# A two-layer transformer kernel: the first layer's routed experts with weights stationary, copied for every 256 tokens, and the zero fill moved to the second layer

## The chip, the cores and the metric

The kernel runs on one core of a Trainium2 chip. The metric is the device time of one execution in microseconds, as the median of the timed runs. A core has five engines with a queue each: TensorE (matmuls; PE in the rows, and PEld for its weight loads), VectorE (DVE), ScalarE (ACT), GpSimd (POOL) and SyncE (SP), which here only issues DMAs. All DMAs of the core run on the same 16 DMA engines. A q behind an engine's name (SPq, PEq) is its sequencer, which issues DMAs and computes addresses.

## The reference, cut to what matters

Each of two layers does a modulated layer norm, an attention, and a modulated feed-forward part with routed experts. The change is in the feed-forward part of the first layer, with 4 x 1024 tokens of 256 numbers, two routed experts of which each token takes one, and a shared expert that every token takes:

```python
gate_scores = xf @ gate_w.T
top1 = jnp.argmax(jax.nn.softmax(gate_scores, axis=-1), axis=-1)
masked = xf[None] * one_hot(top1, 2).T[:, :, None]
h = jax.nn.relu(jnp.einsum('end,edh->enh', masked, w1) + b1[:, None, :])   # w1: [2, 256, 1024]
expert_out = jnp.einsum('enh,ehd->end', h, w2) + b2[:, None, :]            # w2: [2, 1024, 256]
shared = jax.nn.relu(xf @ sw1 + sb1) @ sw2 + sb2
return expert_out.sum(axis=0) + shared
```

The second layer has windowed attention, then a shared and 16 routed experts with 640 slots each; the slots lie in a DRAM buffer of 10240 rows of 258 numbers that must be zero before tokens are scattered into it.

## The kernel before

The first layer (`layer0`) goes in eight chunks of 4 x 128 tokens. In a chunk TensorE does attention, and the shared expert in eight steps of 128 hidden units: `up` (6 matmuls, weights `sw1` stationary, 512 tokens moving), then `hidden` on ScalarE (relu with bias, L569, and a copy rounded to the high part, L572), `lo` on VectorE (the remainder, L801) and `down` (12 matmuls, the hidden values stationary, 256 columns of `sw2` moving, L1055 to L1057). Every product of two numbers is made of three: high by high, high by low, low by high; that is why a product has three matmuls (`product3`, L243 to L245) and why each operand is split. GpSimd scatters the normed rows of each chunk into a DRAM buffer, `ffn_rows`, sorted by expert: one expert's rows from the bottom up, the other's from the top down, with rows of zeros between them. `n0` is the number of rows at the bottom; from it each engine works out the expert of a tile.

The routed experts follow the last chunk, in 33 tiles of 128 rows (`NTILE`). SyncE loads a tile (L424) and stores its result (L428); TensorE transposes the rows (`rows_in_`, L1134), ScalarE and VectorE split them into high and low parts (L647, L897). In `up2` (L1148) the tokens are stationary and the weights of the chosen expert move, 512 columns at a time, in 12 matmuls; VectorE adds the bias (`bias`, L905); TensorE transposes the 1024 hidden values back in eight steps (`turn2`, L1156); ScalarE and VectorE make relu and remainder (L652, L911); `down2` (L1166, L1167) takes 16 matmuls, 8 of 512 and 8 of 256 columns; VectorE adds the rows of constants (`out`, L918, L920). TensorE's order is written out by hand: `up2` of a tile, `down2` of the tile before, `turn2`, then the transposes of the tile after the next. At the fifth tile ScalarE issues one DMA that fills the second layer's slot buffer with zeros (L658, 10320 KB).

The second layer's attention starts with GpSimd, which gathers the routed results of each chunk from DRAM (L1318); VectorE adds the first two chunks (L1469, L1471), GpSimd the others (L1323, L1325). Then turns follow in which all engines work on two or three chunks at once; ScalarE's part ends with an add in turn 0 (L1462) and, from turn 2 on, with a copy (L1428).

## Time and profile before

| | us |
|---|---|
| median of 3 timed runs | 1383.61 (1383.32 to 1386.65) |
| the profiled execution | 1377.99 |
| its span, first to last instruction | 1376.3 |

| busy in the span | us | share |
|---|---|---|
| PE | 1190.9 | 87% |
| PEld | 1052.6 | 76% |
| DVE | 827.5 | 60% |
| ACT | 550.7 | 40% |
| POOL | 541.8 | 39% |

The profile is of one execution. Busy time of PE is made of durations that overlap: a matmul's row lasts until its result is out, while the next one starts earlier, so what a matmul costs is read from start to start. The first layer lasts to about 615 us, of which the routed experts have the stretch from 385 us on; the second layer's attention lasts to about 935 us.

### The profile page before, as it was taken

What the parts mean: (1) busy time and instruction counts of PE and PEld (TensorE: products, weight loads), DVE (VectorE), ACT (ScalarE), POOL (GpSimd) and SP (SyncE); (2) the same over time, 40 slices, a digit from 0 to 9 for tenths busy, and PEclk for the clock granted to TensorE, in tenths of its full rate; (3) what the DMA queues carried; (4) which work ended last, traced back from release to release, by engine and by line L of the source; (5) the groups of instructions that cost most, each with busy time, mean ns of one, the idle gap of its engine ahead of it and who ended that gap; (6) DMA issues with size and microseconds to landing.
All of it is one profiled execution on the core that took longest, in us unless ns stands there. A gap on an engine that the chain in (4) does not pass through costs nothing. (4 is left out here: it accounts for less than half of the span.)

```text
span 1376.3 us, 21014 instructions
## 1 busy us (share of the span) xinstructions
PE 1190.9 (87%) x7207; PEld 1052.6 (76%) x7208; DVE 827.5 (60%) x1719; ACT 550.7 (40%) x1012; POOL 541.8 (39%) x396
## 2 busy tenths in 40 slices
PE   4879999999999999973677887855999799999995
PEld 3668888888988888862566776644887799999995
DVE  1455776654545555545667888865555466666662
ACT  3335565453412211112254344423443455555552
POOL 2222334222200000006664324220566378888886
PEclk9869999999999999995887899966999899999998
DMA  7101110101109961113111000005454657666662
GB/s 261 31 18 37 39 47 17 47 16 28 35 20 161 168 103 39 39 45 109 32 31 47 16 15 25 22 16 170 162 176 146 169 148 174 164 165 158 148 118 39
DMA packets 107260, 116.99 MB, mean 85 GB/s; under 512 B 12574, under 2 KB 98046, under 8 KB 107058
## 3 DMA queue, kind: packets, MB, share of 16 engines
q1 hardware_dynamic: 63954, 70.94, 16.9%
q0 software_dynamic: 21552, 33.91, 11.1%
q10 hardware_dynamic: 21680, 11.16, 6.1%
q8 instruction: 45, 0.74, 0.2%
q14 instruction: 29, 0.24, 0.1%
HBM read 69.29 MB, written 46.55 MB: 84 GB/s over the span
## 5 line engine op out<-in xcount | busy, mean ns | idle before, releaser
L2277 POOL DMA_INDIRECT out<-expert_out,ew_idx x80 | 138.5, 1732 | 34.4 <-issue 20.7
L1318 POOL DMA_INDIRECT gathered<-ffn_out,slots x32 | 36.1, 1128 | 239.1 <-POOLq L251 227.6
L243 PE MATMUL X<-expert_hin,ew_h 128*128 128x320 f32 (+1 forms) x384 | 120.6, 314 | 2.4 <-DVE expert_hin L1880 1.7
L244 PE MATMUL X<-expert_hin,ew_h 128*128 128x320 f32 (+1 forms) x384 | 119.5, 311 | 0.0
L245 PE MATMUL X<-expert_hin,ew_l 128*128 128x320 f32 (+1 forms) x384 | 119.5, 311 | 0.0
L2286 POOL DMA_INDIRECT ew_gains<-batch_gates,ew_batch x80 | 92.2, 1153 | 43.9 <-issue 23.5
L652 ACT ACTIVATE f_parts<-X 128x512 fp32r<-128x512 f32 x66 | 35.9, 595 | 180.6 <-PE X L1156 180.6
L801 DVE TENSOR_TENSOR f_parts<-f_hid,f_parts 128x512 fp32r<-128x512 f32 x64 | 56.9, 890 | 75.4 <-ACT f_parts L572 75.3
L1148 PE MATMUL Y<-rw,f_hS 128*128 (+1 forms) x396 | 102.1, 408 | 0.0
L1166 PE MATMUL X<-rw,f_parts 128*128 (+1 forms) x264 | 94.8, 398 | 1.5 <-DVE f_parts L911 1.5
L2028 POOL DMA_INDIRECT expert_rows<-x,slot x64 | 66.6, 1041 | 56.1 <-DVE x L2138 36.4
L456 POOL DMA_INDIRECT ffn_rows<-b_h,slots x32 | 32.6, 1019 | 136.7 <-DVE slots L790 129.4
L1148 PEld LDWEIGHTS Y<-rw,f_hS 128*128 128x128 f32 x396 | 73.1, 191 | 15.5
L1055 PE MATMUL Y<-sw,f_parts 128*128 128x256 f32 x256 | 76.2, 298 | 0.0
L1056 PE MATMUL Y<-sw,f_parts 128*128 128x256 f32 x256 | 75.1, 294 | 0.0
L1057 PE MATMUL Y<-sw,f_parts 128*128 128x256 f32 x256 | 74.2, 290 | 0.0
L1167 PE MATMUL X<-rw,f_parts 128*128 (+1 forms) x264 | 74.1, 281 | 0.0
L569 ACT ACTIVATE f_hid<-Y,b 128x512 f32<-128x512 f32 x64 | 44.3, 692 | 73.7 <-PE Y L245 73.7
L243 PE MATMUL Y<-ew_dh,expert_acth 128*128 128x256 f32 (+1 forms) x240 | 70.4, 293 | 2.6 <-issue 2.6
L243 PEld LDWEIGHTS X<-expert_hin,ew_h 128*128 128x128 f32 (+1 forms) x384 | 69.7, 182 | 3.4 <-issue 3.1
L1863 ACT CAST expert_acth<-expert_act 128x640 fp32r<-128x640 f32 (+1 forms) x48 | 34.9, 728 | 88.3 <-DVE expert_act L1887 88.3
L244 PEld LDWEIGHTS X<-expert_hin,ew_h 128*128 128x128 f32 (+1 forms) x384 | 69.8, 182 | 0.0
(399 smaller groups left out, 3527.0 us busy)
## 6 DMA issues: line engine op xcount, KB each, us to landing
expert_rows<-a_mem ACTq DMA_DIRECT2D x1, 10320.0 KB, 85.9
ew_rows<-expert_rows SPq DMA_DIRECT2D x16, 645.0 KB, 4.5
ew_raw<-in_L_ffn_w_gate SPq DMA_DIRECT2D x16, 352.0 KB, 5.3
ew_raw<-in_L_ffn_w_up SPq DMA_DIRECT2D x16, 352.0 KB, 6.1
a_xn<-ffn_rows SPq DMA_DIRECT2D x33, 128.0 KB, 2.2
ffn_out<-f_hid SPq DMA_DIRECT2D x33, 128.0 KB, 1.7
staging<-in_L_ffn_w SPq DMA_DIRECT2D x8, 512.0 KB, 3.6
x_residual<-c_x SPq DMA_DIRECT2D x8, 512.0 KB, 2.9
```

The source lines that it names most:

```text
L243: pe.matmul(out, wh, xh, start=start, stop=False)
L244: pe.matmul(out, wh, xl, start=False, stop=False)
L245: return pe.matmul(out, wl, xh, start=False, stop=stop)
L1055: pe.matmul(o, hidh[:, q, bs[b]], w2[:, i, 0], start=i == 0 and b % 2 == 0, stop=False)
L1056: pe.matmul(o, hidh[:, q, bs[b]], w2[:, i, 1], start=False, stop=False)
L1057: ins = pe.matmul(o, hidl[:, q, bs[b]], w2[:, i, 0], start=False, stop=i == HT0 - 1 and b % 2 == 1)
L1148: ins = pe.matmul(Y[:, 2 * q + g], hsT[:, q, j, t_], rw1[:, bass.ds(e, 1), t_, hl, g * TOK:(g + 1) * TOK].rearrange("p o n -> p (o n)"), s ...
L1166: pe.matmul(X[:, 2], hid2[:, 0, h], rw2[:, bass.ds(e, 1), h].rearrange("p o i n -> p (o i n)"), start=h == 0, stop=False)
L1167: ins = pe.matmul(X[:, 2, D:2 * D], hid2[:, 1, h], rw2[:, bass.ds(e, 1), h, 0].rearrange("p o n -> p (o n)"), start=False, stop=h == HT0 - 1)
L2028: pool.indirect_dma_start(dram["rows"], bass.IndirectOffsetOnAxis(slot[:, kk, tt:tt + 1], 0), tiles[:, tt, :], None, bounds_check=SLOTS - ...
L2277: pool.indirect_dma_start(dram["out"], bass.IndirectOffsetOnAxis(idx[:, un.q, j:j + 1], 0), sw.out[:, un.q, j, :], None, compute_op=ALU.ad ...
L2286: pool.indirect_dma_start(gains[:, un.q, j, :], None, dram["gates"], bass.IndirectOffsetOnAxis(batch[:, un.q, j:j + 1], 0), bounds_check=B ...
```

## The change

The routed experts go in 17 pairs of tiles (256 rows, `NPAIR`) in place of 33 tiles. In `up2` the weights are now stationary and 256 tokens move, one step of 128 hidden units at a time, so the hidden values come out as `down2` needs them and `turn2` goes. A stationary operand has no address that is chosen at run time here; so SyncE copies the chosen expert's `w1` (2 MB, four DMAs of 512 KB) for every pair from `rw1` into one of two buffers, `now1`, for which the memory of the shared expert's `sw1` and `sw2` is used (`choose`). The bias, now one number per partition, goes into ScalarE's relu; VectorE picks the expert's column with a small copy per pair (`bias_of`). Steps of `up2` and `down2` alternate, `down2` two steps behind. In each round of SyncE's queue the row load for the pair after the next stands first, then the weight copies for the next pair, then the store of the pair before. Two scatters of zero rows take the place of one, a load of 1 MB of bias rows goes, and ScalarE makes one more small copy in the setup. The zero fill is in four parts now, issued by ScalarE at the ends of turns 0, 1 and 2 (two parts) of the second layer's attention, from a tile of zeros of its own that GpSimd sets before its first gather.

```diff
-S0 = (NT + 1) * P
-NTILE = NT + 1
+S0 = (NT + 2) * P
+NPAIR = (NT + 2) // 2
+ORDER = list(range(NPAIR))
...
+        W2 = 2 * P
+        hsT = hS[:].rearrange("p i t n -> p (i t n)").rearrange("p (q i t n) -> p q i t n", q=2, i=2, t=T2)
+        now1 = (w1, w2[:].rearrange("p h i n -> p (h i n)").rearrange("p (t i n) -> p t i n", t=T2, i=2))
...
-            sp.dma_start(b1rows[:], a["L0_ffn_b1"].rearrange("e h -> (e h)").partition_broadcast(P).rearrange("p (e h) -> p e h", e=2)).then_inc(tables_in, 16)
...
             def load(i):
-                reach(sp, pt_in, i - 3)
-                sp.dma_start(hr[:, i % 4], dram["ffn_rows"][i * P:(i + 1) * P]).then_inc(rows_in[i % 4], 16)
+                reach(sp, pt_in, i - 1)
+                sp.dma_start(hr[:, 2 * (i % 2):2 * (i % 2) + 2], slab("ffn_rows", i)).then_inc(rows_in[i % 2], 16)
...
+                sp.wait_ge(pv_y, i + 1)
+                sp.dma_start(slab("ffn_out", i), y2[:, i % 2]).then_inc(stored[i % 2], 16)
+            sp.wait_ge(endv, EV(0, "n0u"))
+            n0 = sp.value_load(n0u[0:1, 0:1], min_val=0, max_val=B * S)
+
+            def choose(i):
+                if i == 0:
+                    sp.wait_ge(ups, step(NC - 1, HT0 - 1))
+                elif i == 1:
+                    sp.wait_ge(downs, step(NC - 1, HT0 - 1))
+                else:
+                    sp.wait_ge(pt_up, HT0 * (i - 1))
+                e = n0 <= ORDER[i] * W2
+                for g in range(4):
+                    cols = slice(g * 2 * P, (g + 1) * 2 * P)
+                    sp.dma_start(now1[i % 2][:, :, :, cols].bitcast(F32), rw1[:, bass.ds(e, 1), :, :, cols].rearrange("p o t i n -> p (o t) i n").bitcast(F32)).then_inc(now_in[i % 2][g], 16)
+            load(0)
+            load(1)
+            choose(0)
+            for i in range(NPAIR):
+                if i + 2 < NPAIR:
+                    load(i + 2)
+                if i + 1 < NPAIR:
+                    choose(i + 1)
+                if i:
+                    store(i - 1)
+            store(NPAIR - 1)
+            sp.wait_ge(stored[0], 16 * ((NPAIR + 1) // 2))
+            sp.wait_ge(stored[1], 16 * (NPAIR // 2))
...
-                        pool.indirect_dma_start(dram["ffn_rows"], bass.IndirectOffsetOnAxis(zslot[:, 0:1], 0), zrow, None,
-                                                bounds_check=S0 - 1, oob_is_err=False).then_inc(zsent, 16)
+                        for g in range(2):
+                            pool.indirect_dma_start(dram["ffn_rows"], bass.IndirectOffsetOnAxis(zslot[:, g:g + 1], 0), zrow, None,
+                                                    bounds_check=S0 - 1, oob_is_err=False).then_inc(zsent, 16)
...
+            act.copy(b1e[:], X[:, 3, 8:24].rearrange("p (e h) -> p e h", e=2)).then_inc(sa, 1)
...
-            def hid_high(i):
-                act.wait_ge(pt_h, i + 1)
-                for g in range(2):
-                    act.activation(hid2[:, 0, 4 * g:4 * g + 4].rearrange("p h n -> p (h n)"), X[:, g], ACT.Relu).then_inc(pa_h, 1)
+                reach(act, pt_up, HT0 * (i - 1))
+                act.copy(hsT[:, i % 2, 0].rearrange("p t n -> p (t n)"), X[:, 3]).then_inc(pa_in, 1)
+
+            def hidden2(i, h):
+                n = HT0 * i + h
+                act.wait_ge(pt_up, n + 1)
+                if h == 0:
+                    act.wait_ge(pv_b, i + 1)
+                reach(act, pv_lo, n - 3)
+                act.activation(hid2[:, n % 4], Y[:, n % 3, 0:W2], ACT.Relu, bias=b1of[:, i % 2, h:h + 1]).then_inc(pa_h, 1)
+                reach(act, pt_down, n - 5)
+                act.wait_ge(pa_h, PH(n, "relu"))
+                act.copy(hidh2[:, n % 6], hid2[:, n % 4]).then_inc(pa_h, 1)
             in_high(0)
-            in_high(1)
-            for i in range(NTILE):
-                if i == 4:
-                    act.wait_ge(endv, EV(0, "zero"))
-                    act.dma_start(dram["rows"].rearrange("(p q) (i r) -> p (q i) r", p=P, i=2),
-                                  zeros.unsqueeze(1).to_broadcast([P, 2 * SLOTS // P, ROW // 2])).then_inc(zero_out, 16)
-                hid_high(i)
-                if i + 2 < NTILE:
-                    in_high(i + 2)
+            for i in range(NPAIR):
+                for h in range(HT0):
+                    hidden2(i, h)
+                    if h == 4 and i + 1 < NPAIR:
+                        in_high(i + 1)
 
...
-            def bias(i, e):
-                v.wait_ge(pt_up, i + 1)
-                reach(v, pt_h, i)
-                if i == 0:
-                    v.wait_ge(rp, NC)
-                v.tensor_tensor(V2, Y[:, 2 * (i % 2):2 * (i % 2) + 2].rearrange("p a n -> p (a n)"),
-                                b1rows[:, bass.ds(e, 1), :].rearrange("p o n -> p (o n)"), ALU.add).then_inc(pv_v, 1)
-
-            def hid_low(i):
-                for g in range(2):
-                    v.wait_ge(pa_h, 2 * i + g + 1)
-                    v.scalar_tensor_tensor(out=hid2[:, 1, 4 * g:4 * g + 4].rearrange("p h n -> p (h n)"), in0=X[:, g], scalar=0.0,
-                                           in1=hid2[:, 0, 4 * g:4 * g + 4].rearrange("p h n -> p (h n)").bitcast(F32),
-                                           op0=ALU.max, op1=ALU.subtract).then_inc(pv_h, 1)
+            def bias_of(i):
+                reach(v, pa_h, PH(HT0 * (i - 1) - 1, "relu"))
+                e = n0 <= ORDER[i] * W2
+                v.tensor_copy(b1of[:, i % 2], b1e[:, bass.ds(e, 1), :].rearrange("p o n -> p (o n)")).then_inc(pv_b, 1)
+                return e
+
+            def low2(i, h):
+                n = HT0 * i + h
+                v.wait_ge(pa_h, PH(n, "hi"))
+                v.tensor_tensor(hidl2[:, n % 6], hid2[:, n % 4], hidh2[:, n % 6].bitcast(F32), ALU.subtract).then_inc(pv_lo, 1)
 
             def out(i, e):
-                v.wait_ge(pt_down, i + 1)
+                v.wait_ge(pt_down, HT0 * (i + 1))
                 reach(v, stored[i % 2], 16 * (i // 2))
-                v.tensor_tensor(y2[:, i % 2], X[:, 2, 0:D], krow[:, bass.ds(e, 1), :].rearrange("p o n -> p (o n)"), ALU.add).then_inc(pv_y, 1)
-                v.wait_ge(pv_y, PY(i, "row"))
-                v.tensor_tensor(y2[:, i % 2], y2[:, i % 2], X[:, 2, D:2 * D], ALU.add).then_inc(pv_y, 1)
+                o = (X[:, 2] if i % 2 == 0 else Y[:, 3]).rearrange("p (k d) -> p k d", k=2)
+                v.tensor_tensor(y2[:, i % 2], o, krow[:, bass.ds(e, 1), :].to_broadcast([P, 2, D]), ALU.add).then_inc(pv_y, 1)
             in_low(0)
-            in_low(1)
             result(NC - 1)
+            v.wait_ge(sa, SA(0, "b1e"))
+            last, e = None, bias_of(0)
+            for i in range(NPAIR):
+                for h in range(HT0):
+                    low2(i, h)
+                    if h == 1 and i:
+                        if i == 1:
+                            v.wait_ge(rp, NC)
+                        out(i - 1, last)
+                    if h == 4 and i + 1 < NPAIR:
+                        in_low(i + 1)
                 last = e
-            out(NTILE - 1, last)
+                if i + 1 < NPAIR:
+                    e = bias_of(i + 1)
+            out(NPAIR - 1, last)
...
-            def up2(i, e):
-                pe.wait_ge(pv_in, i + 1)
-                reach(pe, pv_v, i - 1)
-                if i == 0:
+            def up2(i, h):
...
+                reach(pe, pa_h, PH(n - 3, "relu"))
+                q, cols = i % 2, slice(h * P, (h + 1) * P)
+                if h % 2 == 0:
+                    pe.wait_ge(now_in[q][h // 2], 16 * (i // 2 + 1))
+                of = lambda t_, j: now1[q][:, t_, j, cols]
                 for t_ in range(T2):
-                    for j, hl in ((0, 0), (0, 1), (1, 0)):
-                        for g in range(2):
-                            ins = pe.matmul(Y[:, 2 * q + g], hsT[:, q, j, t_], rw1[:, bass.ds(e, 1), t_, hl, g * TOK:(g + 1) * TOK].rearrange("p o n -> p (o n)"),
-                                            start=t_ == 0 and j == 0 and hl == 0, stop=t_ == T2 - 1 and j == 1)
+                    ins = product3(pe, Y[:, n % 3, 0:W2], of(t_, 0), of(t_, 1), hsT[:, q, 0, t_], hsT[:, q, 1, t_], t_ == 0, t_ == T2 - 1)
                 ins.then_inc(pt_up, 1)
 
-            def turn2(i):
-                pe.wait_ge(pv_v, i + 1)
-                reach(pe, pv_h, 2 * i)
-                for h in range(HT0):
-                    ins = pe.transpose(X[:, h // 4, (h % 4) * P:(h % 4 + 1) * P], V2[:, h * P:(h + 1) * P], ident[:])
-                ins.then_inc(pt_h, 1)
-
-            def down2(i, e):
-                reach(pe, pv_y, PY(i - 1, "out"))
-                if i == 0:
-                    pe.wait_ge(krow_v, KV(0, "row1"))
-                for h in range(HT0):
-                    if h % 4 == 0:
-                        pe.wait_ge(pv_h, 2 * i + h // 4 + 1)
-                    pe.matmul(X[:, 2], hid2[:, 0, h], rw2[:, bass.ds(e, 1), h].rearrange("p o i n -> p (o i n)"), start=h == 0, stop=False)
-                    ins = pe.matmul(X[:, 2, D:2 * D], hid2[:, 1, h], rw2[:, bass.ds(e, 1), h, 0].rearrange("p o n -> p (o n)"), start=False, stop=h == HT0 - 1)
+            def down2(i, h, e):
+                n = HT0 * i + h
+                pe.wait_ge(pv_lo, n + 1)
+                if h == 0:
+                    reach(pe, pv_y, i - 1)
+                    if i == 0:
+                        pe.wait_ge(krow_v, KV(0, "row1"))
+                o = X[:, 2] if i % 2 == 0 else Y[:, 3]
+                of = lambda j: rw2[:, bass.ds(e, 1), h, j].rearrange("p o n -> p (o n)")
+                for k_ in range(2):
+                    ok, tk = o[:, k_ * D:(k_ + 1) * D], slice(k_ * P, (k_ + 1) * P)
+                    pe.matmul(ok, hidh2[:, n % 6, tk], of(0), start=h == 0 and k_ == 0, stop=False)
+                    pe.matmul(ok, hidh2[:, n % 6, tk], of(1), start=False, stop=False)
+                    ins = pe.matmul(ok, hidl2[:, n % 6, tk], of(0), start=False, stop=h == HT0 - 1 and k_ == 1)
                 ins.then_inc(pt_down, 1)
 
             rows_in_(0)
             down(NC - 1, HT0 - 2)
-            rows_in_(1)
             down(NC - 1, HT0 - 1)
             n0 = pe.value_load(n0u[0:1, 0:1], min_val=0, max_val=B * S)
             last = None
-            for i in range(NTILE):
-                e = n0 <= i * P
-                up2(i, e)
-                if i:
-                    down2(i - 1, last)
-                turn2(i)
-                if i + 2 < NTILE:
-                    rows_in_(i + 2)
+            for i in range(NPAIR):
+                e = n0 <= ORDER[i] * W2
+                for h in range(HT0):
+                    up2(i, h)
+                    if h >= 2:
+                        down2(i, h - 2, e)
+                    elif i:
+                        down2(i - 1, HT0 - 2 + h, last)
+                    if h == 2 and i + 1 < NPAIR:
+                        rows_in_(i + 1)
                 last = e
-            down2(NTILE - 1, last)
+            for h in (HT0 - 2, HT0 - 1):
+                down2(NPAIR - 1, h, last)
...
+            sp.wait_ge(zero_out, 16 * 4)
...
+            pool.memset(zeros[:], 0.0).then_inc(zero_in, 1)
...
+            def clear(i):
+                act.dma_start(dram["rows"][i * SLOTS // 4:(i + 1) * SLOTS // 4].rearrange("(p q) (i r) -> p (q i) r", p=P, i=2),
+                              zeros[:].unsqueeze(1).to_broadcast([P, SLOTS // 2 // P, ROW // 2])).then_inc(zero_out, 16)
...
+                if isinstance(c, int) and c < 3:
+                    clear(c)
+                    if c == 2:
+                        clear(3)
```

## Rows read from the trace of the kernel before

**Rows 1.** Windows: us, PE PEld DVE ACT POOL busy (count), clock, DMA share, GB/s.
```profile
340.00:378.00 38.00, 38.00 (x263) 35.00 (x262) 19.58 (x46) 17.69 (x29) 8.67 (x7) 1.00 0.09 32
460.00:480.00 20.00, 20.00 (x115) 17.25 (x114) 10.88 (x19) 4.05 (x9) 0.00 (x0) 1.00 1.23 164
```

**Rows 2.** Timeline of one tile, TensorE: start, us, engine, line, operation.
```profile
469.64 0.40 PE L1166 MATMUL X<-rw,f_parts 128*128 x1
...
472.47 1.03 PE L1156 MATMUL X<-ident,f_gated 128*128 128x128 f32 x8
...
473.34 0.38 PE L1134 MATMUL X<-ident,a_xn 128*128 128x128 f32 x2
...
476.37 0.40 PE L1166 MATMUL X<-rw,f_parts 128*128 x1
```

**Rows 3.** Timeline of one step of the shared experts.
```profile
377.45 0.28 PE L1055 MATMUL Y<-sw,f_parts 128*128 128x256 f32 x1
...
377.65 0.69 ACT L569 ACTIVATE f_hid<-Y,b 128x512 f32<-128x512 f32 x1 [1.42 <-PE Y L245]
...
378.43 0.62 ACT L572 CAST f_parts<-f_hid 128x512 fp32r<-128x512 f32 x1
...
378.87 0.40 PE L243 MATMUL Y<-f_hS,sw 128*128 128x512 f32 x1
...
379.08 0.69 DVE L801 TENSOR_TENSOR f_parts<-f_hid,f_parts 128x512 fp32r<-128x512 f32 x1 [2.12 <-ACT f_parts L572]
```

**Rows 4.** One line, 400 to 405 us: address registers in TensorE's queue, ns.
```profile
L1166 PEldq ALU_OP  x8: 32/32/32, 401.0 to 401.9; - x8
```

**Rows 5.** Groups by shape, 385 to 612 us: busy us, mean ns.
```profile
L897 DVE TENSOR_TENSOR f_hS<-X,f_hS 128x256 fp32r<-128x256 f32 x31 | 12.8, 414 | 0.0
...
L647 ACT CAST f_hS<-X 128x256 fp32r<-128x256 f32 x31 | 11.8, 381 | 0.0
```

**Rows 6.** Windows while two SBUF copies run, columns as in group 1.
```profile
937.00:938.00 1.00, 0.00 (x0) 0.00 (x0) 1.00 (x2) 0.45 (x2) 0.00 (x0) 0.50 1.02 335
938.00:939.00 1.00, 0.00 (x0) 0.00 (x0) 0.60 (x2) 0.00 (x0) 0.00 (x0) 0.50 1.01 339
```

**Rows 7.** Tile view of those two copies: issue ns, time to landing.
```profile
L1969 SPq DMA_DIRECT2D sw_rows<-x x2: 624/689/754, 935.1 to 935.9; - x2
...
DMA to landing us min/median/max: 3.9/4.2/4.5
```

**Rows 8.** DMA issue of the zero fill; row loads landing beside it.
```profile
expert_rows<-a_mem ACTq DMA_DIRECT2D x1, 10320.0 KB, 85.9
...
DMA to landing us min/median/max: 1.9/10.6/12.1
```

**Rows 9.** Timeline of the stage's start.
```profile
380.03 0.40 PE L245 MATMUL Y<-f_hS,sw 128*128 128x512 f32 x1
...
385.07 1.10 PE L1148 MATMUL Y<-rw,f_hS 128*128 x4
...
385.27 1.22 DVE L808 TENSOR_TENSOR f_gated<-Y,gbrow 128x1024 f32<-128x1024 f32 x1 [0.59 <-PE Y L1057]
```

**Rows 10.** Timeline of the stage's end, VectorE.
```profile
612.85 0.42 DVE L920 TENSOR_TENSOR f_hid<-f_hid,X 128x256 f32<-128x256 f32 x1
```

**Rows 11.** Landing of the last stores; DMA issues of larger stores.
```profile
DMA to landing us min/median/max: 1.7/1.7/1.7
...
x_residual<-c_x SPq DMA_DIRECT2D x8, 512.0 KB, 2.9
```

**Rows 12.** Timeline of ScalarE's queue and GpSimd: zero fill, gathers, a memset.
```profile
413.22 0.66 ACTq L658 DMA_DIRECT2D expert_rows<-a_mem  x1
...
709.76 1.01 POOL L1318 DMA_INDIRECT gathered<-ffn_out,slots  x1 [0.31 <-issue]
...
727.36 2.35 POOL L1323 TENSOR_TENSOR gathered<-gathered,gbrow 128x1024 f32<-128x1024 f32 x1
...
935.15 0.20 POOL L2012 MEMSET trif<- 128x128 f32 x1 [4.15 <-POOLq L1208]
```

More of the change, by code:

```diff
@@ L323, in layer0 @@
         hr = xnA[:].rearrange("p (i d) -> p i d", i=4)
-        hsT = hS[:, 0].rearrange("p t n -> p (t n)").rearrange("p (q i t n) -> p q i t n", q=2, i=2, t=T2)
-        V2 = tmp[:].rearrange("p b d -> p (b d)")
-        hid2 = work[:, 0:16 * P].rearrange("p (i h n) -> p i h n", i=2, h=HT0)
-        y2 = hid[:, 0].rearrange("p (q d) -> p q d", q=2)
+        W2 = 2 * P
+        hsT = hS[:].rearrange("p i t n -> p (i t n)").rearrange("p (q i t n) -> p q i t n", q=2, i=2, t=T2)
+        hid2 = hid[:].rearrange("p q n -> p (q n)").rearrange("p (q n) -> p q n", q=4)
+        hidh2 = work[:, 0:3 * TOK].rearrange("p (i n) -> p i n", i=6)
+        hidl2 = work[:, 3 * TOK:6 * TOK].rearrange("p (i n) -> p i n", i=6)
+        y2 = tmp[:].rearrange("p (q k) d -> p q k d", q=2)
+        now1 = (w1, w2[:].rearrange("p h i n -> p (h i n)").rearrange("p (t i n) -> p t i n", t=T2, i=2))
         parts = []
@@ L378, in layer0 @@
         tables_in = sem("tables_in", s)
-        rows_in = [sem(f"p2_rows{i}", s) for i in range(4)]
+        rows_in = [sem(f"p2_rows{i}", s) for i in range(2)]
         stored = [sem(f"p2_stored{i}", s) for i in range(2)]
-        pt_in, pt_up, pt_h, pt_down = sems("p2_pe_in", "p2_pe_up", "p2_pe_turn", "p2_pe_down")
-        pa_in, pa_h, pv_in, pv_v, pv_h, pv_y = sems("p2_act_in", "p2_act_hid", "p2_vec_in", "p2_vec_bias", "p2_vec_hid", "p2_vec_y")
-        PY = Steps("row out")
+        pt_in, pt_up, pt_down = sems("p2_pe_in", "p2_pe_up", "p2_pe_down")
+        pa_in, pa_h, pv_in, pv_b, pv_lo, pv_y = sems("p2_act_in", "p2_act_hid", "p2_vec_in", "p2_vec_bias", "p2_vec_low", "p2_vec_y")
+        PH = Steps("relu hi")
+        now_in = [[sem(f"p2_now{q}_{g}", s) for g in range(4)] for q in range(2)]
         block = s.enter_context(nc.Block())
@@ L426, in store @@
             def store(i):
-                sp.wait_ge(pv_y, PY(i, "out"))
-                sp.dma_start(dram["ffn_out"][i * P:(i + 1) * P], y2[:, i % 2]).then_inc(stored[i % 2], 16)
-            for i in range(4):
-                load(i)
-            for i in range(NTILE):
-                if i + 4 < NTILE:
-                    load(i + 4)
-                store(i)
-            sp.wait_ge(zero_out, 16)
-            sp.wait_ge(stored[0], 16 * ((NTILE + 1) // 2))
-            sp.wait_ge(stored[1], 16 * (NTILE // 2))
+                sp.wait_ge(pv_y, i + 1)
@@ L508, in _ @@
             pool.wait_ge(sent, 16 * NT)
-            pool.wait_ge(zsent, 16)
+            pool.wait_ge(zsent, 16 * 2)
         @block.scalar
@@ L794, in slot_b @@
                     v.tensor_copy(n0u[:], n0f[:]).then_inc(endv, 1)
-                    v.tensor_tensor(zslot[:], place[:, 0:1], n0f[:], ALU.add).then_inc(endv, 1)
+                    v.tensor_tensor(zslot[:], place[:, 0:2], n0f[:].to_broadcast([P, 2]), ALU.add).then_inc(endv, 1)
                     v.wait_ge(av, AV(c, "comb"))
@@ L919, in out @@
-                v.wait_ge(pv_y, PY(i, "row"))
-                v.tensor_tensor(y2[:, i % 2], y2[:, i % 2], X[:, 2, D:2 * D], ALU.add).then_inc(pv_y, 1)
+                o = (X[:, 2] if i % 2 == 0 else Y[:, 3]).rearrange("p (k d) -> p k d", k=2)
+                v.tensor_tensor(y2[:, i % 2], o, krow[:, bass.ds(e, 1), :].to_broadcast([P, 2, D]), ALU.add).then_inc(pv_y, 1)
             in_low(0)
-            in_low(1)
             result(NC - 1)
             v.wait_ge(krow_v, KV(0, "row1"))
-            last = None
@@ L926, in _ @@
-            for i in range(NTILE):
-                e = n0 <= i * P
-                bias(i, e)
-                if i:
-                    out(i - 1, last)
-                hid_low(i)
-                if i + 2 < NTILE:
-                    in_low(i + 2)
+            v.wait_ge(sa, SA(0, "b1e"))
[9 more added lines that the diff above has]
+                        in_low(i + 1)
@@ L1175, in _ @@
             last = None
-            for i in range(NTILE):
-                e = n0 <= i * P
-                up2(i, e)
-                if i:
-                    down2(i - 1, last)
-                turn2(i)
-                if i + 2 < NTILE:
-                    rows_in_(i + 2)
+            for i in range(NPAIR):
[8 more added lines that the diff above has]
+                        rows_in_(i + 1)
                 last = e
-            down2(NTILE - 1, last)
+            for h in (HT0 - 2, HT0 - 1):
+                down2(NPAIR - 1, h, last)
 def layer1_weights(nc, sb, s):
```

34 lines of the change are left out of this document (19 added, 15 removed).

## The prediction

> **What bounds the kernel now.** Read the table of windows first. In the routed experts' stage of the first layer (about 385 to 612 us) a window of 20 us holds 20.00 us of matmul at the full clock, while VectorE has 10.9 and ScalarE 4.1 us in it; in the shared experts' stage before it 38.00 of 38 us are matmul [rows 1]. That holds while the zero fill moves 164 GB/s beside it, so neither the DMA nor the two other compute engines set the pace. The next view is the timeline of one tile of 128 tokens: the same matmul comes again 6.73 us later [rows 2], and there are NTILE = 33 tiles. So this stage is a sum of matmul spacings, start to start; durations overlap and don't count.
>
> **The spacing of the new form.** A pair of tiles (256 tokens) takes 96 matmuls of 256 columns, each with a weight load of its own, and four transposes. The shared experts already run that form: twelve from 377.45 to 378.87 us, 1.42 us or 0.118 us each [rows 3]. Eight transposes start at 472.47 and what follows starts at 473.34: 0.109 us each [rows 2]. A pair therefore costs 96 x 0.118 = 11.36 us, with its transposes (0.44 us) 11.80 us, against 2 x 6.73 = 13.46 us for two tiles. The product columns are the same (2 x (20 x 512 + 8 x 256) = 96 x 256): what goes is 16 of 20 transposes.
> Sum of the loop: 33 x 6.73 = 222.1 us now; 17 x 11.36 + 16 x 0.44 = 200.2 us after (the first transposes lie ahead of the loop, and the 34th tile is padding). Difference -21.9 us.
> Two things could stretch that spacing. One is the address registers of 16 dynamic weights per pair. Now eight of them pass TensorE's queue within 0.9 us together with their 16 matmuls and loads [rows 4], about 0.06 us per matmul against the 0.118 us that one takes: nothing is added. The other is the chain relu, rounded copy, remainder, for which each half step of `down2` waits. With 512 columns it lasts from 377.65 to 379.77 us, 2.12 us [rows 3]; 256-wide operations of the same engines take 0.38 and 0.41 us [rows 5], which with the same gaps makes about 1.35 us. Between `up2(h)` and `down2(h)` lie four half steps of 0.71 us less the matmul's drain of 0.16 us, 2.68 us: enough even for the 512-wide chain. Only at the seam of two pairs does something come in between: `bias_of` (at most the 0.41 us of a 256-wide operation) stands on VectorE behind the last remainder, and the next pair's first relu on ScalarE waits for it, with everything of ScalarE queued behind. With the 256-wide chain that relu comes 0.35 us late, inside the cover; with the 512-wide one the seam opens by 0.6 us. So 0 to 0.6 us x 16 = 0 to 10 us; I take 0, by the 256-wide rows.
>
> **The weight copies.** Per pair SyncE issues four copies of 512 KB, a row load and a store of 256 KB each: 2.62 MB in 11.8 us, 222 GB/s. The nearest row is `sw_rows<-x`, 512 KB from SBUF to SBUF in pieces of 1 KB like these: while two of them run, the DMA engines are full and move 335 to 339 GB/s [rows 6]. At 335 GB/s a pair needs 7.8 us of its 11.8. The copies for pair i+1 are issued when `up2` of pair i-1 is done, a whole pair ahead, so they are hidden, and so are the row loads. SyncE's new wait in front of them (`pt_up`) holds up one store, whose buffer is wanted two pairs later.
>
> **The ends of the stage.** The first copy waits for the last `up` of the shared experts, done at 380.03 + 0.40 = 380.43 us [rows 9]; lone copies landed 3.9 and 4.5 us after issue [rows 7], here 384.3 to 384.9. TensorE has `down` to do until 385.07 [rows 9]. If the four copies shared the engines evenly, all would land at about 388.5; so 0 to 3.5 us, I take 0.3. The first relu waits for `bias_of`, which stands behind `result` on VectorE (385.27 + 1.22 + 0.41 = 386.9 us [rows 9]), so the first `down2` starts at 386.9 + 1.35 = 388.2, while three `up2` end at 385.4 + 2.1 = 387.5: 0.7 us. The second zero scatter delays the row loads by one more indirect transfer on GpSimd (1.0 us by the nearest, [rows 12]); they stay ahead of the copies, which land last.
> After: 385.4 + 0.7 + 200.2 = 586.3 us. The last `down2` waits for its chain (1.35 to 2.12 us and drain against two half steps): 0.1 to 0.9 us, I take 0.2; with the drain 586.7 us. Then a 512-wide operation on VectorE (0.69 us [rows 3]) and the store of 256 KB, between the 1.7 us of 128 KB and the 2.9 us of 512 KB [rows 11], I take 2.1: the stage ends at 589.5 us. Now it ends at 612.85 + 0.42 + 1.7 = 615.0 us [rows 10, 11]. The stage loses 25.5 us, 21.9 in the loop and 3.6 at its ends.
>
> **The rest.** A memset on GpSimd stands ahead of the second layer's first gather: 0.2 us by one of that size [rows 12]. The added 16-column copy in ScalarE's setup: 0 to 0.4 us by [rows 5], I take 0.1. The zero fill lies beside full TensorE work now, so removing it there gives nothing. Its four parts cost ScalarE four issues of at most 0.66 us [rows 12], most of them where ScalarE waits anyway: 0 to 2.6, I take 0.6 us. While it ran, row loads landed after 10.6 us [rows 8], so gathers beside it may be some 10 us late; the last one has 17.6 us until its first use (709.76 to 727.36) [rows 12]: nothing.
> Total: -25.5 + 0.2 + 0.1 + 0.6 = -24.6 us. The profiled execution took 1377.99 us, the median of the timed runs is 1383.61, 1.0041 times that. 1377.99 - 24.6 = 1353.4, times 1.0041: **1359 us**.
>
> **Rivals.**
> Slower: the copies become the bound, in every pair, at the weights' semaphore. The stage would be as long as now at (229.9 - 4.2) / 17 = 13.3 us per pair (229.9 is the stage now, 4.2 the ends after), that is 197 GB/s; below that rate the kernel is slower. The far row is the zero fill at 164 GB/s [rows 1]: 16.0 us per pair, 17 x 16.0 = 272 us in place of 200, and 1359 + 72 = 1431 us. Against it: that fill goes to HBM in pieces of 516 bytes; the row of this very form moved 335. Chance 8%.
> A rule speaks for this rival: the Trainium skill, "DMA: Bandwidth & Descriptors", section "Anatomy of one DMA — SWDGE (gpsimd) path", gives a software-issued DMA a fixed cost of about 2.0 us plus its bytes at 436 GB/s. By that estimate, one after the other, a pair's six transfers take 4 x 3.2 + 2 x 2.6 = 18 us and the kernel 1465 us. The trace does not agree for hardware-issued copies in flight together: two issued 0.75 us apart landed 3.9 and 4.5 us after their issue, some 1.4 us apart.
> Half of the gain is lost at the seams and the start: the chain is as slow as the 512-wide rows, and the first copies share the engines evenly. Price 10 + 3.2 us, 1372 us. For it: each pair begins with a wait for VectorE that the present loop does not have. Chance 13%.
> The gain is spent in the second layer: ScalarE is held at the last part of the zero fill until the one ahead of it has left, 85.9 / 4 = 21.5 us [rows 8], inside the attention loop: 1380 us. Against it: the present fill, four times as large, held ScalarE's queue for 0.66 us. Chance 4%.
>
> **How the numbers follow.** The forecast has 75%, the rivals 8, 13 and 4%. Downwards the range takes in the low ends (start 0.3, chain 0.1, clears 0.6, store 0.4 us) and most of the 5.6 us by which the median lies above the profiled execution, which need not come again; upwards the second rival: 1354 to 1372 us. Out of it fall 12%. About 0.3% (4 us) is what can be told from no change. Faster by more: forecast and second rival, 88%; within: the third, 4%; slower: the first, 8%.
>
> **What would show it.** Right: the same matmul 11.8 us apart in consecutive pairs; no idle time of TensorE at the copies; a DMA share near two thirds; the stage's end near 589 us; the second layer as long as before. Wrong: TensorE waiting for `sw1` or `sw2` from a DMA, or for VectorE's remainder at each seam, or ScalarE idle behind its own DMA issue.

## The result, and the profile after

The changed kernel takes 1359.6 us (median of four runs, 1355.78 to 1359.81), the kernel before beside it 1383.46 us (1379.48 to 1386.65): ratio 0.9823, 95% interval 0.9805 to 0.9842, 23.9 us less. The profiled execution took 1359.42 us with a span of 1357.7.

The same two windows as in [rows 1], of the profile after (columns as there):

```profile
340.00:378.00 38.00, 38.00 (x260) 34.94 (x259) 21.50 (x55) 17.35 (x28) 9.85 (x8) 1.00 0.08 28
460.00:480.00 20.00, 20.00 (x172) 20.00 (x171) 7.62 (x19) 12.46 (x30) 0.00 (x0) 1.00 0.77 250
```

The routed stage is still full TensorE work at the full clock; VectorE has become lighter, ScalarE heavier, and the DMA engines move weights and rows instead of a zero fill: 250 GB/s in this window, which is not a whole number of pairs, and over ten whole pairs (404.0 to 522.1 us) 224 GB/s at a share of DMA time of 0.69. The timeline of TensorE, the transposes of three pairs that follow one another (start in us, busy us of the group):

```profile
452.58 0.60 PE L1160 MATMUL X<-ident,a_xn 128*128 128x128 f32 x4
464.39 0.60 PE L1160 MATMUL X<-ident,a_xn 128*128 128x128 f32 x4
476.20 0.60 PE L1160 MATMUL X<-ident,a_xn 128*128 128x128 f32 x4
```

They are 11.81 us apart, and so is every pair from 393.54 to 570.65 us: (570.65 - 393.54) / 15 = 11.81, against 2 x 6.73 = 13.46 in [rows 2]. Who waits for whom between 370 and 620 us (total us, times, longest), three groups, and the landing of the 68 weight copies (us, from the view of the tile):

```profile
ACT f_hid L680 <- DVE b1of L930: 10.0, 16, 0.6
PEld X L1191 <- issue: 1.7, 1, 1.7
PE X L1191 <- DVE f_parts L936: 1.5, 1, 1.5
```

```profile
DMA to landing us min/median/max: 3.3/5.0/7.6
```

TensorE waits once, 1.5 us at the start (the PEld group is the weight load of that same matmul), and never for a copy. At each of the 16 seams ScalarE waits 0.6 us for the bias, and TensorE doesn't notice. The start of the stage, which answers to [rows 9] (timeline; in brackets the engine's idle time before it and what ended that):

```profile
388.92 1.23 DVE L835 TENSOR_TENSOR f_gated<-Y,gbrow 128x1024 f32<-128x1024 f32 x1 [1.04 <-PE Y L1082]
...
390.06 0.16 DVE L930 COPY b1of<-b1e 128x8 f32 x1
...
390.23 2.00 POOL L484 TENSOR_TENSOR x<-x,f_gated 128x1024 f32<-128x1024 f32 x1 [14.64 <-DVE f_gated L835]
...
390.32 0.47 ACT L680 ACTIVATE f_hid<-Y,b1of 128x256 f32<-128x256 f32 x1 [3.69 <-PE Y L246]
...
390.83 0.41 ACT L683 CAST f_parts<-f_hid 128x256 fp32r<-128x256 f32 x1
390.90 0.28 PE L246 MATMUL Y<-f_hS,sw 128*128 128x256 f32 x1
...
391.26 1.25 DVE L936 TENSOR_TENSOR f_parts<-f_hid,f_parts 128x256 fp32r<-128x256 f32 x1 [1.04 <-ACT f_parts L683]
...
392.71 0.39 PE L1191 MATMUL X<-rw,f_parts 128*128 x1 [1.52 <-DVE f_parts L936]
```

Here lies the one gap: the last matmul of the last `up2` that can run begins at 390.90, the first `down2` at 392.71. The remainder (L936) that it waits for takes 1.25 us, where later ones take 0.42. The end of the stage, which answers to [rows 10, 11]:

```profile
591.22 0.28 PE L1193 MATMUL X<-rw,f_parts 128*128 128x256 f32 x1
591.54 0.69 DVE L942 TENSOR_TENSOR f_gated<-X,a_exp 128x512 f32<-128x512 f32 x1 [1.08 <-PE X L1193]
592.26 0.36 SPq L433 DMA_DIRECT2D ffn_out<-f_gated  x1
594.82 0.21 POOL L1358 MEMSET zeros<- 128x129 f32 x1 [202.59 <-POOLq L252]
594.82 0.37 SPq L1323 DMA_DIRECT2D qkv_raw<-in_L_attn_W_qkv  x1
```

In the second layer ScalarE's queue meets two parts of the zero fill one behind the other:

```profile
731.24 0.54 ACTq L1470 DMA_DIRECT2D expert_rows<-zeros  x1
...
731.82 15.94 ACTq L1470 DMA_DIRECT2D expert_rows<-zeros  x1
...
748.36 2.12 ACT L1453 ACTIVATE b_zpairs<-Y,parity 128x1024 f32<-128x1024 f32 x2 [12.92 <-issue]
```

The fourth part's issue lasts 15.94 us, and ScalarE does nothing else for 12.92 us.

Where the time went, from three profiles (us). "Stage" runs from the last `up` matmul of the shared experts to SyncE's first load of the second layer, "attention" from there to GpSimd's memset of `trif` ([rows 12] has it for before):

| | last `up` | stage | attention | rest | span |
|---|---|---|---|---|---|
| before | 380.03 | 235.43 | 319.7 | 441.2 | 1376.3 |
| after | 383.74 | 211.08 | 320.0 | 442.9 | 1357.7 |
| after, second profile | 382.85 | 211.08 | 320.2 | 441.9 | 1356.0 |

The stage loses 24.35 us. Between the two profiled executions only 18.6 us are left of it, because 3.71 us ahead of the stage, 0.3 us in the attention and 1.7 us behind it went the other way. Ahead of the stage and behind the attention lies code which the change hardly touches (a copy of 16 columns in the setup, one table load less, a second scatter of zeros), and the kernels below, most of them with the very same instructions up to there, reach the last `up` anywhere between 377.40 and 384.48 us. TensorE's granted clock goes with it: from 100 to 377 us it is 0.97 in the execution with 377.40, 0.95 in that of the kernel before (380.03), 0.94 in both executions of the changed kernel, and 0.93 in the one with 384.48.

### The profile page after: what moved, and what is told of

It reads as the page before. It is cut to its first block and busy times, and to the rows that moved or that the text cites. A ratio compares the mean times of both kernels' runs of the same rounds, so it can differ in the third digit from the quotient of the medians.

```text
span 1357.7 us, 22078 instructions
## 1 busy us (share of the span) xinstructions
PE 1171.7 (86%) x7653; PEld 1064.1 (78%) x7654; DVE 784.6 (58%) x1708; ACT 633.8 (47%) x1203; POOL 545.4 (40%) x398
## 5 line engine op out<-in xcount | busy, mean ns | idle before, releaser
L244 PE MATMUL Y<-f_hS,sw 128*128 128x256 f32 (+1 forms) x400 | 135.3, 338 | 0.0
L245 PE MATMUL Y<-f_hS,sw 128*128 128x256 f32 (+1 forms) x400 | 128.2, 320 | 0.0
L246 PE MATMUL Y<-f_hS,sw 128*128 128x256 f32 (+1 forms) x400 | 127.8, 319 | 0.0
L936 DVE TENSOR_TENSOR f_parts<-f_hid,f_parts 128x256 fp32r<-128x256 f32 x136 | 58.5, 431 | 118.4 <-ACT f_parts L683 118.4
L2326 POOL DMA_INDIRECT ew_gains<-batch_gates,ew_batch x80 | 96.2, 1202 | 43.3 <-issue 23.2
L680 ACT ACTIVATE f_hid<-Y,b1of 128x256 f32<-128x256 f32 x136 | 64.5, 474 | 65.0 <-DVE f_parts L936 27.6
L244 PEld LDWEIGHTS Y<-f_hS,sw 128*128 128x128 f32 x400 | 76.5, 191 | 7.3 <-issue 3.8
L246 PEld LDWEIGHTS Y<-f_hS,sw 128*128 128x128 f32 x400 | 75.9, 190 | 5.9
L245 PEld LDWEIGHTS Y<-f_hS,sw 128*128 128x128 f32 x400 | 76.2, 190 | 4.4 <-issue 1.4
```

Of the source, the lines that this page charges most:

```text
L244: pe.matmul(out, wh, xh, start=start, stop=False)
L245: pe.matmul(out, wh, xl, start=False, stop=False)
L246: return pe.matmul(out, wl, xh, start=False, stop=stop)
L680: act.activation(hid2[:, n % 4], Y[:, n % 3, 0:W2], ACT.Relu, bias=b1of[:, i % 2, h:h + 1]).then_inc(pa_h, 1)
L936: v.tensor_tensor(hidl2[:, n % 6], hid2[:, n % 4], hidh2[:, n % 6].bitcast(F32), ALU.subtract).then_inc(pv_lo, 1)
L2326: pool.indirect_dma_start(gains[:, un.q, j, :], None, dram["gates"], bass.IndirectOffsetOnAxis(batch[:, un.q, j:j + 1], 0), bounds_check=B ...
```

## Experiments

**The transposes put back.**

```diff
                     up2(i, h)
+                    for k_ in range(2):
+                        pe.transpose(X[:, 0, k_ * P:(k_ + 1) * P], ident[:], ident[:])
```

> The changed kernel with two extra transposes (of the identity, into a bank of PSUM that nobody reads) behind every up half step: 16 per pair, the number that the change took out. If the gain is TensorE's transposes alone, at 0.109 us each they cost 16 x 0.109 = 1.74 us per pair and 17 x 1.74 = 29.7 us in all: the pair goes from 11.8 to 13.5 us, the stage to about the length that it had in the kernel before, and the kernel to 1359.6 + 29.7 = 1389 us. If the gain came from somewhere else (the lighter VectorE, the zero fill taken out of this stage, the longer reach of the row loads), TensorE would have time over and the extra transposes would cost clearly less, 0 to 10 us.

Median 1386.78 us, the kernel before beside it 1381.65: 1.0036 (1.0017 to 1.0055). Two pairs in the timeline:

```profile
455.03 0.60 PE L1160 MATMUL X<-ident,a_xn 128*128 128x128 f32 x4
468.60 0.60 PE L1160 MATMUL X<-ident,a_xn 128*128 128x128 f32 x4
```

The pair is 13.57 us, 1.76 more, and the stage 240.10 us, 29.0 more than the changed kernel's: the gain of the change is gone, with copies, pairs and moved fill all in place. The stage is even 4.7 us longer than the kernel before's: a pair takes 13.57 us where two tiles took 13.46, and 34 tiles run in place of 33. TensorE's transposes are the gain.

**Only the fill moved**, in the kernel before: the issue leaves ScalarE's loop over the tiles, and the second layer's `clear` comes in as the change has it.

```diff
-                if i == 4:
-                    act.wait_ge(endv, EV(0, "zero"))
-                    act.dma_start(dram["rows"].rearrange("(p q) (i r) -> p (q i) r", p=P, i=2),
-                                  zeros.unsqueeze(1).to_broadcast([P, 2 * SLOTS // P, ROW // 2])).then_inc(zero_out, 16)
```

> The kernel before with nothing but the zero fill moved: out of the routed stage, into the second layer's attention in four parts, as the change does it. Theory: the fill lay beside full TensorE work and hid there, and in the second layer the one long hold of ScalarE (15.9 us at the fourth part) is made up by the next chunk: no difference, 0 to +1 us (ratio 0.999 to 1.002). Rivals: the fill had cost the routed stage time (faster by several us, part of the gain of the change is this); or the hold of ScalarE is on the path (slower by 3 to 13 us).

1381.66 against 1381.65 us, ratio 0.9994 (0.9973 to 1.0015): no difference. The tiles are 6.73 us apart with the fill beside them and without it, and in the second layer ScalarE's hold behind the third part, 16.57 us here, doesn't show in the time either.

**The fill kept**, in the changed kernel: one DMA ahead of the third pair, none in the second layer.

```diff
             for i in range(NPAIR):
+                if i == 2:
+                    act.dma_start(dram["rows"].rearrange("(p q) (i r) -> p (q i) r", p=P, i=2),
+                                  zrow[:, 0:ROW // 2].unsqueeze(1).to_broadcast([P, 2 * SLOTS // P, ROW // 2])).then_inc(zero_out, 16)
```

> The changed kernel with the zero fill left in the first layer: one DMA of 10.3 MB, issued by ScalarE ahead of the third pair, and none in the second layer. Theory: the DMA engines are the shared resource. The copies need 7.8 of 11.8 us per pair, the fill alone 85.9 us of full engines. From 410 us on 14 pairs and the fill want 14 x 7.8 + 85.9 = 195 us, and only 181 us are left in the stage: packed without a gap it ends 14 us later; if the two queues share evenly, the copies get half of 335 GB/s, a pair takes 15.6 us while the fill runs (about 170 us, 11 pairs), 42 us later. So 1373 to 1401 us, with TensorE waiting for the copies' semaphore. Rival: the fill yields to the copies or is slowed alone, TensorE does not wait, and the time is that of the changed kernel, 1359 us.

Median 1366.4 us, 0.9882 (0.9851 to 0.9913): slower than the changed kernel, by less than the theory's low end. The fill takes 103.0 us instead of 85.9 [rows 8]. Windows with it and behind it (columns as in [rows 1]), and the wait:

```profile
440.00:460.00 20.00, 20.00 (x171) 20.00 (x171) 8.62 (x19) 12.55 (x30) 0.00 (x0) 1.00 1.12 312
...
480.00:500.00 20.00, 17.88 (x150) 17.48 (x148) 7.68 (x18) 11.88 (x27) 0.00 (x0) 1.00 1.13 311
...
540.00:560.00 20.00, 20.00 (x172) 20.00 (x171) 8.60 (x19) 12.60 (x29) 0.00 (x0) 1.00 0.70 224
```

```profile
PE Y L244 <- DMA sw<-rw: 4.2, 5, 1.3
```

The first pairs beside the fill keep their 11.81 us, then the copies fall behind, five pairs take 12.5 to 13.3 us, and the stage is 216.59 us, 5.5 longer. The theory had the price wrong: it counted the fill as 85.9 us of full engines, but with the copies the engines moved 311 to 312 GB/s in these windows, where the fill beside the old loop's rows kept the share of DMA time full at 164 GB/s [rows 1]. A full share alone therefore doesn't tell how much room is left. The direction held: beside the copies the fill is not free.

**More copies**, once two of four and once all four issued a second time behind the first, into free tiles (the diff is that of two):

```diff
+                    if g in (0, 1):
+                        reach(sp, more_in[g], 16 * i)
+                        sp.dma_start(more[g].rearrange("p (o i n) -> p o i n", o=T2, i=2), rw1[:, bass.ds(e, 1), :, :, cols].rearrange("p o t i n -> p (o t) i n").bitcast(F32)).then_inc(more_in[g], 16)
```

> The changed kernel with two of the four weight copies issued a second time, into free tiles: 3.67 MB per pair. At 335 to 339 GB/s that is 10.8 to 11.0 us of DMA against 11.8 us of TensorE: still hidden, the pair stays 11.8 us, the time that of the changed kernel (1359 us, within 3), TensorE does not wait for a copy. Rival: the copies are not spread over the whole pair (they can only start when the pair ahead has left the buffer, and the first group is wanted at once), so that a share above some 80% already shows as waits at the start of a pair: 0.5 to 1.5 us per pair, 8 to 25 us in all.

> The changed kernel with each of the four weight copies issued a second time, into free tiles: 4.72 MB per pair instead of 2.62. At the 335 to 339 GB/s that two such copies reached, a pair needs 13.9 to 14.1 us of DMA and TensorE 11.8: the copies become the bound, TensorE waits for them at the start of each pair, the pair is 13.9 to 14.1 us long and the kernel about 16 x 2.2 = 35 us slower than the changed one, some 1395 us. If the rate of many copies in flight is higher than that of two (the profile of the changed kernel shows single microseconds above it), less. If a fixed cost per copy ruled, eight copies and two transfers of rows one behind the other would take far longer than 20 us per pair, over 1490 us.

With half as many more: 1358.78 us, pairs 11.81 apart, the stage 211.23 us (0.15 more), TensorE waits 0.7 us in all. With twice as many: 1387.85 us, 1.0038 (1.0014 to 1.0061), the stage 240.09 us. A window of each, first the former, then the latter, and the latter's wait:

```profile
460.00:480.00 20.00, 20.00 (x171) 20.00 (x171) 8.16 (x20) 12.89 (x30) 0.00 (x0) 1.00 0.99 324
```

```profile
480.00:500.00 20.00, 15.44 (x127) 15.02 (x127) 5.71 (x14) 9.45 (x22) 0.00 (x0) 1.00 1.05 343
```

```profile
PE Y L244 <- DMA sw<-rw: 21.7, 20, 2.6
```

From the second pair's transposes at 392.10 to the last ones at 597.38 a pair takes 13.69 us: 4.72 MB in that are 345 GB/s, close to the 335 to 339 of [rows 6]. The copies of the change sit at about two thirds of what the engines give (224 GB/s over ten pairs), and even at 324 GB/s, also the mean of the former over ten pairs, at a share of 1.00, they hide.

**The row loads behind the copies.**

```diff
+            choose(0)
             load(0)
             load(1)
-            choose(0)
```

> The changed kernel with the first two row loads issued behind the first four weight copies instead of ahead of them, nothing else. Now the row loads have landed long before TensorE turns the first rows at 385.4 us. Behind the copies the load is issued at 384.3 + 3.9 = 388.2 us and lands 3.2 to 7.0 us later (5.4 at the median), at 391.4 to 395.2; the transposes stand ahead of the last two half steps of the shared experts in TensorE's order, so TensorE idles 6 to 10 us there and the kernel is 6 to 10 us longer (about 1367 us). Rival: the wait is hidden, because the first up half step has to wait for the copies and for VectorE anyway: no difference.

1365.75 us, 0.9894 (0.9827 to 0.9961). The line of TensorE's wait:

```profile
PE X L1160 <- DMA a_xn<-ffn_rows: 8.3, 1, 8.3
```

The stage is 221.10 us, 10.0 longer; the time shows less of it, because the profiled execution reached the last `up` early, at 378.41 us. "Row loads first in the queue" is worth that much: 512 KB of rows that land early against 2 MB that nobody wants before the rows.

**The gap at the start**, by two edits, one at a time. The bias ahead of `result` on VectorE:

```diff
             in_low(0)
+            v.wait_ge(sa, SA(0, "b1e"))
+            last, e = None, bias_of(0)
             result(NC - 1)
             v.wait_ge(krow_v, KV(0, "row1"))
```

> The changed kernel with VectorE's first copy of the chosen bias put ahead of its result step, so that ScalarE's first relu does not wait for the 1.23 us of that step. TensorE's gap ahead of the first down half step is 1.5 us in the changed kernel. Theory A (the chain): the gap comes from the late relu; it shrinks by about 0.9 us or closes. Theory B (GpSimd): the first remainder on VectorE took 1.25 us instead of 0.42 because GpSimd's addition of 2.00 us ran beside it and began earlier; then the remainder still ends with GpSimd's addition, at about the same time after the last up half step, and the gap stays near 1.5 us. The time as a whole cannot show 1 us; the row of the gap can.

And GpSimd's addition held back, VectorE as it was:

```diff
+            pool.wait_ge(pv_lo, 4)
             result(NC - 1)
```

> The changed kernel with GpSimd's last addition (x plus the shared experts' result, 2.00 us) held back until VectorE has done four remainders, VectorE's order unchanged. Theory B (GpSimd's addition stretches the first remainder): that remainder takes 0.42 us again, ends 0.83 us earlier, and TensorE's gap ahead of the first down half step falls from 1.5 to 0.7 us, the 0.7 us that the bias chain alone would give; a later remainder is stretched instead, inside its cover. Theory A (the chain alone): the gap stays 1.5 us.

First the kernel with the bias ahead, then the one with GpSimd held back (timeline):

```profile
391.19 0.38 PE L1191 MATMUL X<-rw,f_parts 128*128 x1 [1.52 <-DVE f_parts L936]
```

```profile
390.16 0.42 DVE L937 TENSOR_TENSOR f_parts<-f_hid,f_parts 128x256 fp32r<-128x256 f32 x1 [1.04 <-ACT f_parts L684]
...
390.78 0.39 PE L1192 MATMUL X<-rw,f_parts 128*128 x1 [0.70 <-DVE f_parts L937]
```

This is theory B: an earlier relu alone changes nothing (1.52 us); GpSimd out of the way alone brings the remainder back to 0.42 us and the gap to 0.70. The 0.70 us that are left are the late bias, as the kernel with both edits shows below.

**The parts of the zero fill**, all four in the third turn, and none behind another:

```diff
-                if isinstance(c, int) and c < 3:
-                    clear(c)
-                    if c == 2:
-                        clear(3)
+                if isinstance(c, int) and c == 2:
+                    for i in range(4):
+                        clear(i)
```

and for the other, in the same place:

```diff
+                if isinstance(c, int) and c in (0, 1, 2, NC - 1):
+                    clear(min(c, 3))
```

> The changed kernel with all four parts of the zero fill issued one behind the other in the third turn of the second layer's attention. In the changed kernel the one part that is issued right behind another holds ScalarE for 15.9 us, and the two chunks that follow make it up. Theory (an issue is held until most of the part ahead has been moved, some 16 to 22 us each at full engines): ScalarE is held three times, 50 to 60 us in a row; the loop can make up about what it made up there, 10 to 15 us, so the kernel gets 35 to 50 us longer, some 1395 to 1410 us. Rival (ScalarE has that much slack in the attention, or the hold is bounded once): within 5 us of the changed kernel, 1359 to 1364 us.

> The changed kernel with the fourth part of the zero fill in the last turn of the second layer's attention instead of right behind the third, so that no two of them are in the queue together. Theory: the hold of 15.9 us disappears from ScalarE's queue and the third chunk comes 2 to 3 us earlier, but the chunks behind it had made that up, so the second layer is as long as in the changed kernel: 1359 us, within 1.5. Rival: the hold was on the path, 2.6 us or more are won.

Together: 1400.41 us, 1.0130 (1.0089 to 1.0171), the attention 364.5 us instead of 320. Apart: 1357.57 us, 0.9821 (0.9796 to 0.9846), the attention 319.6. ScalarE with the four together:

```profile
731.22 14.09 ACTq L1470 DMA_DIRECT2D expert_rows<-zeros  x1
...
745.34 45.47 ACTq L1470 DMA_DIRECT2D expert_rows<-zeros  x2
791.41 2.12 ACT L1453 ACTIVATE b_zpairs<-Y,parity 128x1024 f32<-128x1024 f32 x2 [56.67 <-issue]
```

A wait of 56.67 us costs 44, one of 12.92 us costs nothing that shows: the difference, some 12 us, is about the slack that ScalarE has there. In the changed kernel the step after the hold comes 153.5 us into the layer (748.36 - 594.82), in the kernel without it 149.1 (743.22 - 594.10), and the attention ends within 0.4 us of the other.

**All of it in one kernel**: bias ahead, GpSimd held back, parts apart. Beside it the changed kernel again, with no edit.

> What the experiments point to in one kernel: the bias copy ahead of VectorE's result step, GpSimd's last addition held back until four remainders are done, and the fourth part of the zero fill moved to the last turn. Theory: TensorE's gap ahead of the first down half step closes (1.5 us in the changed kernel, 1.5 with the bias alone, 0.7 with GpSimd alone, 0 to 0.2 with both); with the zero fill 0 to 1 us more. So 1.3 to 2.5 us less than the changed kernel, 1357 to 1358 us: seen in the profile's row of the gap, hardly in the time. Rival: the held addition stretches a remainder later on and opens a gap there, or delays the first store; then nothing is won.

> The changed kernel itself, once more and beside the others, with no edit: a second profile and more timed executions. Theory: the routed stage is the same to 0.1 us (pairs 11.81 us apart, first down half step 1.5 us late), and what differs between two profiles lies in code that the change does not touch, where the granted clock falls at other moments: the start of the routed stage, 381.6 us in the kernel before and 385.4 in the changed one, moves by several us from one execution to the next. Rival: the changed kernel always reaches the stage some 4 us later, because of the copy added to the setup or the moved buffers: then it starts at 385 us again and the median is above the other kernel's by that much.

Both together: 1355.41 us, 0.9797 (0.9765 to 0.9828); the changed kernel: 1357.21 us, 0.9813 (0.9785 to 0.9840). In the first the first `down2` begins 0.07 us behind the last `up2` (391.94 to 392.01), and its stage is 209.64 us, 1.44 less than the changed kernel's 211.08; the held addition still stretches a remainder, now one that nobody waits for:

```profile
395.64 2.01 POOL L484 TENSOR_TENSOR x<-x,f_gated 128x1024 f32<-128x1024 f32 x1 [19.31 <-DVE f_parts L937]
```

```profile
396.57 1.36 DVE L937 TENSOR_TENSOR f_parts<-f_hid,f_parts 128x256 fp32r<-128x256 f32 x1 [1.01 <-ACT f_parts L684]
```

In the times the two cannot be told apart. The second profile of the changed kernel repeats the stage to 0.01 us, while its start lies 0.9 us earlier. That the copy in the setup always delays the stage by 4 us is refuted too: with the same instructions up to there the kernel with the transposes put back reached the last `up` at 377.40 us, 2.6 us ahead of the kernel before.

## Why the prediction came out near, and which steps did not

- **The pair.** 11.80 us forecast, 11.81 measured, and the experiment that puts the transposes back shows that they are the gain. The dynamic weights' registers added nothing.
- **The seam.** The relu comes 0.62 us late at a seam, not 0.35, and stays inside the cover, as taken. The rival that stretched the seams by 0.6 us did not come true.
- **The copies.** Hidden, with a share of DMA time of 0.69 and 224 GB/s over ten pairs, where two thirds and 222 were named. The rival in which they become the bound is real as a mechanism, but its point lies where the prediction's SBUF row had it: at twice the copies TensorE waits, at one and a half times not. The fit that the Trainium skill, "DMA: Bandwidth & Descriptors", section "Anatomy of one DMA — SWDGE (gpsimd) path", states for a transfer issued by GpSimd would, as an estimate and one transfer after the other, make 8 x 3.2 + 2 x 2.6 = 30.8 us of the pair with twice the copies; 13.69 were measured. It does not carry over to copies that SyncE issues and that are in flight together.
- **The start of the stage: missed.** The prediction took 0.3 us for the copies and 0.7 for `bias_of` behind `result`. The copies cost nothing, the gap was 1.5 us. The 0.7 was the right size for its cause, as GpSimd held back shows (0.70); what was left out is GpSimd's own addition, released by the same `result`, which holds up the first remainder by 0.83 us. The first `down2` came 8.97 us behind the last `up` (383.74 to 392.71) where 8.2 were forecast (380.03 to 388.2).
- **The end of the stage.** The chain took 0.25 us (590.15 to 590.52 between two `down2`, less one spacing of 0.12), 0.2 were forecast, and the last store landed 2.1 us after its issue, as forecast. Some 0.46 us from a landing to SyncE's next load stand in no term, but they are there in both kernels (613.30 + 1.7 to 615.46 before, 592.26 + 2.1 to 594.82 after) and cancel. So the stage gained 24.35 us instead of 25.5 mainly by the start, 0.8 us, and by the loop, 198.8 us from the first `down2` to the end of the last (392.71 to 591.50) where 198.5 were forecast. And of the 3.6 us that the forecast gave to the ends, 1.5 are not the change's: the profile of before, from which they were read, had a low granted clock there once (last section).
- **The zero fill in the first layer.** Beside the old loop it was free, as forecast. The prediction did not price what it would have cost beside the new one: 5.5 us of the stage. The move gains nothing by itself, but it keeps 5.5 us of the gain.
- **The four parts in the second layer: missed.** The prediction gave each issue at most 0.66 us by the row of the lone fill, and used that row against the rival in which ScalarE is held. A lone DMA was the wrong row for one that stands behind another: the hold came, 15.94 us of the 21.5 that the rival named. It cost nothing that shows because ScalarE had slack there, not because the issue was short; the 0.6 us taken for the issues were not seen either (attention 320.0 us against 319.7).
- **The number.** 1359 came from scaling the profiled sum by 1.0041. That the profile of before lay 5.6 us under its median fits the wandering ahead of and behind what the change touches, and the profile after lay at its own median, so that factor did not come again. From one profile to the other the gain is 18.6 us, in the medians 23.9 and 24.5, in the stage 24.35. So the agreement with 1359.6 to 0.6 us is partly luck; the second series of the same kernel had 1357.2.

## What to carry to other kernels

Where one engine is full, count its instructions at their measured spacing; the spacing of a pair held here to 0.1%, while the misses were at the start of the stage, where two engines' last operations of the old stage met the first ones of the new, and in issues of DMAs that a lone one had stood for. A transfer that is free beside one loop is to be priced again beside the next. And the order in one DMA queue was worth 10 us here: what is wanted first goes first, and two large transfers behind one another can hold the engine that issues them.

## What the runs showed of the hardware that was not expected

- **GpSimd holds up VectorE.** A remainder on VectorE with two inputs from SBUF takes 0.42 us alone; beside GpSimd's 2.00 us addition it took 1.25, and ended at 392.51, 0.28 us after that addition (390.23 + 2.00). With the addition moved it was 0.42 again, and in the kernel with both edits the one that the addition then met took 1.36 and again ended 0.28 us after it (396.57 + 1.36 against 395.64 + 2.01). The Trainium skill, "SBUF — State Buffer", section "Who interferes with whom", says that a VectorE instruction with two SBUF inputs contends with a GpSimd instruction that reads SBUF, and calls the contention an exclusive lock. The traces agree: each of these remainders ended only behind the addition.
- **An issue can wait for the DMA ahead of it.** 10.3 MB in one DMA are issued in 0.66 us [rows 12], a quarter of that behind another quarter in 15.94 (14.09 with four in a row), and the two behind that in 45.47 together; a quarter with none in flight ahead of it took 0.54 to 0.65. What limits it the runs do not tell.
- **TensorE's clock after an idle stretch.** In the profile of before TensorE idles 2.14 us until 390.17 at the start of the routed stage, and then the granted clock is 0.60 and 0.55, near the lower level of 1.2 GHz, for 4 us:

```profile
391.00:393.00 2.00, 2.00 (x10) 1.61 (x9) 1.07 (x2) 1.35 (x3) 0.00 (x0) 0.60 0.00 0
393.00:395.00 2.00, 2.00 (x7) 1.57 (x6) 0.55 (x2) 0.00 (x0) 0.00 (x0) 0.55 0.00 0
```

That tile took 8.24 us instead of 6.7. The kernel with only the fill moved has the same idle stretch and 6.71 us: so 1.5 of the 24.35 us that the stage gained belong to that one execution of the kernel before, and against a stage without it (233.85 us) the change gains 22.8.
